# A GRU's input projection in eight chunks of 32 steps instead of four of 64, its products spread evenly behind the steps

**Profiler page.** How to read it: one execution, slowest core, us unless ns; L and a number is a source line. 1 busy time by engine, 2 the same in 40 slices (tenths; PEclk the granted TensorE clock), 3 DMA queues, 4 the chain that set the end, 5 groups by cost and what they waited for, 6 DMA issues and landing times. The chain is left out here.

```text
span 1854.4 us, 76207 instructions
## 1 busy us (share of the span) xinstructions
PE 1626.7 (88%) x31467; PEld 1189.2 (64%) x31467; DVE 1175.4 (63%) x4213; ACT 912.7 (49%) x3261; POOL 601.3 (32%) x1805
## 2 busy tenths in 40 slices
PE   6999999999999989997389983788888788699999
PEld 2788888888888889997256642345555555444444
DVE  4677777767777778887745437565556666474231
ACT  4444455445545455554435446267666767532130
POOL 0233333323333334333445434133233233481000
PEclk9898989989899975555589995799889889699999
DMA  7001000020000011100536434100000000040001
GB/s 281 26 5 51 4 4 28 4 102 4 5 4 5 5 50 39 56 22 23 173 113 246 131 125 155 50 1 1 0 0 0 0 0 0 1 136 14 32 1 46
DMA packets 30102, 90.27 MB, mean 49 GB/s; under 512 B 4832, under 2 KB 4960, under 8 KB 29664
## 3 DMA queue, kind: packets, MB, share of 16 engines
q1 hardware_dynamic: 23392, 64.88, 10.2%
q0 software_dynamic: 6400, 20.98, 3.4%
HBM read 66.90 MB, written 18.87 MB: 46 GB/s over the span
## 5 line engine op out<-in xcount | busy, mean ns | idle before, releaser
L353 PE MATMUL bank<-arena 128*128 128x8 f16 x12288 | 504.2, 172 | 32.5 <-DVE arena L537 27.3
L356 PE MATMUL bank<-arena 128*128 128x16 f16 x12288 | 497.9, 184 | 3.3 <-issue 3.1
L353 PEld LDWEIGHTS bank<-arena 128*128 128x128 f16 x12288 | 422.1, 99 | 85.3 <-ACT bank L441 57.0
L356 PEld LDWEIGHTS bank<-arena 128*128 128x128 f16 x12288 | 415.7, 99 | 3.8 <-issue 3.4
L616 POOL TENSOR_TENSOR arena<-arena 128x16 f32<-128x16 f32 x512 | 116.9, 228 | 589.9 <-DVE arena L541 575.4
L411 ACT ACTIVATE arena<-arena 128x16 f32<-128x16 f32 x512 | 114.2, 223 | 340.0 <-DVE arena L520 339.9
L520 DVE TENSOR_REDUCE arena<-bank 128x16 f32<-128x48 f32 x512 | 99.4, 194 | 132.6 <-PE bank L356 127.8
L531 DVE TENSOR_TENSOR_SCAN arena<-arena,bank 128x64 f32<-128x64 f32 x512 | 146.7, 286 | 20.2 <-ACT arena L411 6.0
L1879 PE MATMUL bank<-arena 128*128 128x512 f16 x704 | 152.3, 379 | 1.7 <-PEq L1400 1.7
L1435 PE MATMUL bank<-arena 128*128 128x512 f16 x576 | 144.4, 406 | 4.5 <-DVE arena L1679 4.5
L537 DVE TENSOR_TENSOR_SCAN arena<-arena 128x48 f16<-128x48 f32 x512 | 134.2, 262 | 5.9 <-ACT arena L421 0.3
(11 more groups left out here) (201 smaller groups left out, 2659.8 us busy)
## 6 DMA issues: line engine op xcount, KB each, us to landing
arena<-yrows SPq DMA_DIRECT2D x16, 512.0 KB, 3.8
arena<-in_wgu SPq DMA_DIRECT2D x8, 768.0 KB, 5.2
arena<-in_xT SPq DMA_DIRECT2D x4, 1024.0 KB, 5.4
hrows<-arena SPq DMA_DIRECT2D x16, 256.0 KB, 3.8
arena<-in_xtok SPq DMA_DIRECT2D x16, 256.0 KB, 7.9
out_y<-arena SPq DMA_DIRECT2D x16, 256.0 KB, 2.0
arena<-in_wih SPq DMA_DIRECT2D x4, 768.0 KB, 8.7
arena<-in_whh SPq DMA_DIRECT2D x4, 768.0 KB, 6.0
```

The lines of the kernel that those rows point to most:

```text
L353: mm = nc.tensor.matmul(dst[:, j * B:(j + 1) * B, 1], w, h[:, 0], start=home not in opened, stop=False, skip_group_check=True)
L356: mm = nc.tensor.matmul(dst[:, j * B:(j + 1) * B, 1:3], w, h.rearrange("p a c -> p c a"), start=home not in opened, stop=False, skip_group ...
```

**Timings so far.**

| what | value |
|---|---|
| median of the runs | 1859.44 us |
| the profiled execution's own time | 1856.18 us |
| its span | 1854.4 us |
| mean granted TensorE clock | 0.841 of 2.4 GHz |
| TensorE matmul busy | 1626.7 us, 88% |
| VectorE, ScalarE, GpSimd busy | 1175.4, 912.7, 601.3 us |
| first product of step 0 | 54.58 us |
| recurrent products (8 and 16 columns), busy | 504.2 and 497.9 us |
| projection products behind the steps, busy | 133.7 us for 432 |
| last step's first product | 867.24 us |

**Reference program.**

```python
def cell(h, x):
    gi = x @ W_ih + b_ih
    gh = h @ W_hh + b_hh
    i_r, i_z, i_n = jnp.split(gi, 3, axis=-1)
    h_r, h_z, h_n = jnp.split(gh, 3, axis=-1)
    r = jax.nn.sigmoid(i_r + h_r)
    z = jax.nn.sigmoid(i_z + h_z)
    n = jnp.tanh(i_n + r * h_n)
    h_new = (1.0 - z) * n + z * h
    return (h_new, h_new)
xs = jnp.swapaxes(inputs, 0, 1)
_, hs = jax.lax.scan(cell, initial_state, xs)
...
x = x + _L0_ffn_ref(_L0_cond_ref(cond_2048, x, ...), ...)
x = x + _L1_ffn_ref(_L1_cond_ref(x, cond_2048[:, None, :], ...), L1_ffn_w1, L1_ffn_w2, L1_ffn_w3)
```

**Patch.** A chunk is now 256 columns (32 steps), so there are eight. The first is projected ahead of step 0, ten slabs at once in halves of five banks and the last two in halves that have been read. The other seven run behind the steps of the chunk before each, four or five products behind every step; two slabs share bank 7 and are evicted together. The columns of x still come in loads of 512, but the first 512 in two loads, and their split into parts is done by 256. The six weight sums of the first quarter move from the prologue into steps, and a Sigmoid at the start of ScalarE's stream makes its table load early. The conditioning product moves from one depth per step in 32 steps to two per step in 16 steps, from step 38 of the last 64. The load of its weights moves behind the later loads of expert weights. The buffers in SBUF are laid out anew.

```diff
 TC = CH // B
+GC = 256
+NGC = NTOK // GC
+TG = GC // B
 G3 = 3 * D
...
-        m = Mem(arena, base)
+        wal = Mem(arena, base).take([3, WN // P // NCH], F32)
+        whhs = Mem(arena, base + 4 * KT * GM * P).take([2, KT, GM, P], F16)
+        m = Mem(arena, base + 8 * KT * GM * P)
+        raw = m.take([4, G3], F32)
+        loads_at = m.at
         wihs = m.take([2, KT, GM, P], F16)
-        whhs = m.take([2, KT, GM, P], F16)
-        assert m.at == base + 8 * KT * GM * P
-        gi_even = m.take([TC, 6, 2 * B], F32)
-        loads_at = m.at
         wel = Mem(arena, m.at).take([KT, 2 * D], F32)
...
         xs = m.take([2, KT, CH], F16)
-        raw_at = m.at
-        raw = m.take([4, G3], F32)
-        odd = Mem(arena, raw_at)
-        gi = [gi_even, odd.take([TC, 6, 2 * B], F32)]
-        assert odd.at <= m.at
-        wal = m.take([3, WN // P // NCH], F32)
+        gi = [m.take([TG, 6, 2 * B], F32) for _ in range(2)]
         mv = m.take([2, 2, KT * B, 3], F16)
...
         ORDER = gru_order()
-        SHIFT0 = 16
+        SHIFT0, SHIFTS = 38, 2
         SPLIT0 = 4
...
         LO_AT = {1: 0, 2: 1, 3: 2, 4: 3}
-        FILL0, EVERY = 3, 5
-        EVAC_AT = {FILL0 + EVERY * mt + EVERY - 2: mt for mt in range(GM)}
-        ABS_AT = {step + 3: mt for step, mt in EVAC_AT.items() if mt < 6}
-        assert max(EVAC_AT) < TC - 1
-
-        def filled(step):
-
-            mt, i = divmod(step - FILL0, EVERY)
-            if mt < 0 or mt >= GM or i == EVERY - 1:
-                return ()
-            return range(12 * mt + 3 * i, 12 * mt + 3 * i + 3)
+        ABS_AT = {first + 4 * i: (c, i) for c, first in enumerate((9, 41, TC + 9, 2 * TC + 9)) for i in range(6)}
+        FILLS = (5, 5, 5, 5, 4, 5, 5, 5, 5, 4, 4, 4, 4, 4, 4, 4) * 2
+        assert len(FILLS) == TG and sum(FILLS) == 12 * GM
+
+        def filled(t):
+
+            window, i = divmod(t + 1, TG)
+            if window + 1 >= NGC:
+                return window + 1, range(0)
+            return window + 1, range(sum(FILLS[:i]) if t > 0 else 0, sum(FILLS[:i + 1]))
+
+        def half_of(c):
+
+            return slice(c % 2 * GC, (c % 2 + 1) * GC)
...
         HOME = {(0, 0): 0, (1, 0): 1, (2, 0): 2, (0, 1): 3, (1, 1): 4, (2, 1): 5}
-        FIRST_BANKS = (0, 1, 3, 7)
+        FIRST_SLOTS = [(b, half) for b in (0, 1, 3, 7, 4) for half in range(2)]
...
                 sp.dma_start(wrf[:, :, :], wr).then_inc(small_in, 16)
-                sp.dma_start(xc[:, :, :], xT[:, :, 0:CH]).then_inc(x_in, 16)
+                sp.dma_start(xc[:, :, 0:GC], xT[:, :, 0:GC]).then_inc(x_in, 16)
                 for i in range(2 * KT):
...
+                sp.dma_start(xc[:, :, GC:CH], xT[:, :, GC:CH]).then_inc(x_in, 16)
                 load_w_quarter(0)
...
-                    sp.wait_ge(x_lo, c * KT)
+                    sp.wait_ge(x_lo, 2 * c * KT)
                     sp.dma_start(xc[:, :, :], xT[:, :, bass.ts(c, CH)]).then_inc(x_in, 16)
...
-                sp.wait_ge(gi_mm, NCH * GM)
-                sp.dma_start(wel[:, :, :], wemb).then_inc(we_in, 16)
                 for n in range(3, NGU + 3):
+                    if n == NGU - 1:
+                        sp.wait_ge(gi_mm, NGC * GM)
+                        sp.dma_start(wel[:, :, :], wemb).then_inc(we_in, 16)
...
-                    for group in range(GM // 4):
+                    n_first = len(FIRST_SLOTS)
+                    for k in range(KT):
+                        pe.wait_ge(x_lo, k + 1)
+                        pe.wait_ge(w_lo, k + 1)
+                        for mt in range(n_first):
+                            b, half = FIRST_SLOTS[mt]
+                            for n, (wp, xp) in enumerate(((0, 0), (0, 1), (1, 0))):
+                                mm = nc.tensor.matmul(bank[b][:, half_of(half)], wihs[:, wp, k, mt, :],
+                                                      xs[:, xp, k, half_of(0)], start=(k == 0 and n == 0 and half == 0),
+                                                      stop=(k == KT - 1 and n == 2), skip_group_check=True)
+                            if k == KT - 1:
+                                mm.then_inc(gi_mm, 1)
+                    for mt in range(n_first, GM):
+                        b, half = FIRST_SLOTS[2 * (mt - n_first)]
+
+                        pe.wait_ge(gi_evac, 2 * (mt - n_first) + 2)
                         for k in range(KT):
-                            if group == 0:
-                                pe.wait_ge(x_lo, k + 1)
-                                pe.wait_ge(w_lo, k + 1)
-                            for i in range(4):
-                                mt = 4 * group + i
-                                if k == 0 and group > 0:
-
-                                    pe.wait_ge(gi_evac, mt - 3)
-                                for n, (wp, xp) in enumerate(((0, 0), (0, 1), (1, 0))):
-                                    mm = nc.tensor.matmul(bank[FIRST_BANKS[i]][:, :], wihs[:, wp, k, mt, :], xs[:, xp, k, :],
-                                                          start=(k == 0 and n == 0), stop=(k == KT - 1 and n == 2))
-                                if k == KT - 1:
-                                    mm.then_inc(gi_mm, 1)
+                            for n, (wp, xp) in enumerate(((0, 0), (0, 1), (1, 0))):
+                                mm = nc.tensor.matmul(bank[b][:, half_of(half)], wihs[:, wp, k, mt, :],
+                                                      xs[:, xp, k, half_of(0)], start=(k == 0 and n == 0),
+                                                      stop=(k == KT - 1 and n == 2), skip_group_check=True)
+                        mm.then_inc(gi_mm, 1)
...
                     wp, xp = ((0, 0), (0, 1), (1, 0))[n]
-                    if i % 12 == 0:
+                    if i % 24 == 0:
...
                         pe.wait_ge(x_lo, c * KT + k + 1)
-                    mm = nc.tensor.matmul(bank[7][:, :], wihs[:, wp, k, mt, :], xs[:, xp, k, :],
-                                          start=(i % 12 == 0), stop=(i % 12 == 11))
+                    mm = nc.tensor.matmul(bank[7][:, half_of(mt)], wihs[:, wp, k, mt, :], xs[:, xp, k, half_of(c)],
+                                          start=(i % 24 == 0), stop=(i % 12 == 11), skip_group_check=True)
                     if i % 12 == 11:
...
                         pe.wait_ge(we_in, 16)
-                        pe.wait_ge(gi_evac, NCH * GM)
+                        pe.wait_ge(gi_evac, NGC * GM)
                     mm = nc.tensor.matmul(bank[7][:, m * B:(m + 1) * B], wel[:, k, m * P:(m + 1) * P], cond[:, k, :],
...
                 for t in range(T):
-                    c, i = t // TC, t % TC
                     step(t)
-                    if c < NCH - 1:
-                        for n in filled(i):
-                            project_part(c + 1, n)
-                    elif SHIFT0 <= i < SHIFT0 + 8 * KT:
-                        shift_part(i - SHIFT0)
+                    c, parts = filled(t)
+                    for n in parts:
+                        project_part(c, n)
+                    i = t - (NCH - 1) * TC - SHIFT0
+                    if 0 <= i < 8 * KT // SHIFTS:
+                        for n in range(SHIFTS * i, SHIFTS * i + SHIFTS):
+                            shift_part(n)
...
                 act.wait_ge(small_in, 6 * 16)
+                A.activation(fn[:, 0, 3:4], ident[:, 0:1], ACT.Sigmoid)
                 A.activation(id1[:, :], ident, ACT.Copy).then_inc(consts_done, 1)
...
                 A.activation(mv[:, 1, 0, :, 2], h0, ACT.Copy, scale=SX).then_inc(h_init, 1)
+                def high_x(c, k):
+                    A.activation(xs[:, 0, k, half_of(c)], xc[:, k, half_of(c)], ACT.Copy, scale=SX).then_inc(x_hi, 1)
+
                 for i in range(2 * KT):
...
                         for k in range(KT):
-                            A.activation(xs[:, 0, k, :], xc[:, k, :], ACT.Copy, scale=SX).then_inc(x_hi, 1)
+                            high_x(0, k)
+                act.wait_ge(x_in, 32)
+                for k in range(KT):
+                    high_x(1, k)
                 act.wait_ge(consts_done, 3)
...
-                    A.activation(B4[:, 0:4, :, 3], gi[t // TC % 2][:, t % TC, 0:4], ACT.Copy).then_inc(gi_staged, 1)
+                    A.activation(B4[:, 0:4, :, 3], gi[t // TG % 2][:, t % TG, 0:4], ACT.Copy).then_inc(gi_staged, 1)
...
-                    if t % TC == 0:
-                        act.wait_ge(gi_evac, (t // TC + 1) * GM)
-                    A.activation(B4[:, 5 + t % 2, :, 3], gi[t // TC % 2][:, t % TC, 5], ACT.Copy)
+                    if t % TG == 0:
+                        act.wait_ge(gi_evac, (t // TG + 1) * GM)
+                    A.activation(B4[:, 5 + t % 2, :, 3], gi[t // TG % 2][:, t % TG, 5], ACT.Copy)
                 def stage_z1(t):
-                    A.activation(B4[:, 4, :, 3], gi[t // TC % 2][:, t % TC, 4], ACT.Copy).then_inc(gi_tail, 1)
```

(54 more changed lines are left out.)

**Estimate beforehand.** The recurrence was taken to set the end, with TensorE fully busy in steps with input products and the prologue adding directly. 1859.4 - 15.5 - 20 = 1824, stated as 1826 us for extra collisions, range 1815 to 1843.

**After the run.** Run time went down by 1.5%.

The changed kernel takes 1831.54 us (median of 4 runs, 1827.19 to 1832.29) against 1859.16 us before: a ratio of 0.9847, 95% interval 0.9834 to 0.986, or 27.6 us less. The profiled execution took 1830.81 us with a span of 1828.9 us, 25.5 us under the span before.

What follows compares the result with a forecast made beforehand.

Steps and rivals of the forecast that it cites:

- a shorter prologue: Ahead of step 0: half the columns projected, twelve evictions from near 31 us ending near 38.5 to 39.5; 15.5 us saved.
- the steps: Recurrent steps: 224 at 3.08 take 690 us, the last 32 take 97 plus 8; 795 against 816, 20 us saved.
- 2 us kept back: Added to the sum of 1824 us for extra collisions with the weight splits, giving 1826 us.
- The strongest way to lose: Steps: thinly spread products lose the 2.4 GHz clock; steps 3.45, 83 us more, about 1905 us; slower given 0.07.
- The base: Steps with 4 or 5 products of 256 columns: 2.9 to 3.0 us each, about the chain's own 2.97 to 3.0.
- The allowance of 0.08 per step: Added in the 224 steps with products, for paired evictions and six more weight sums, making 3.08 us a step.
- The conditioning product: Last 32 steps: four float32 passes a step, 0.24 each, overflow the idle that two just filled; 8 us more.

**Why the forecast of 1826 us held, with two terms off.**

The forecast was a sum: 15.5 us from a shorter prologue, 20 us from the steps, 2 us kept back. The measured 1831.5 us lies in its range of 1815 to 1843. Direction and mechanism were right. The sizes were not: the prologue gave 20.9 us and the steps 5.4, a quarter of their forecast. That the total came within 6 us is partly luck, since the two errors have opposite signs.

**The main cause** is that the projection products now stand in time that TensorE would have idled in, at the full clock, so that half of the first chunk could leave the prologue for less than it cost there. An empty step takes 2.97 us, set by the chain from TensorE over VectorE and ScalarE back to TensorE; a step's own products take 2.46, so about 0.5 us is free in each. Three products of 512 columns (0.64) overfilled it and an empty fifth step wasted it; four or five of 256 columns (0.43 to 0.54) fill it. With the spread alone in the old kernel, 3, 2, 3, 2, 2 products instead of 3, 3, 3, 3, 0, the time fell by 18 us (ratio 0.9904), so the rest of the change adds about 11 us to it by the ratios: its steps begin 20.7 us earlier, and steps 0 to 254 take 11.9 us longer than in the old kernel with the spread. With everything but the spread, 6, 6, 6, 0 in the new kernel, it did not fall at all (ratio 1.0031), although its steps also began some 20 us earlier. So the shorter prologue pays only with the spread: bunched, the products moved out of the prologue cost as much behind the steps, or more.

**The prologue: right kind, too small.** Forecast 15.5 us, measured 20.9 (first product of step 0 at 33.73 instead of 54.58). I put the evictions' start at 31 and the end near 39. They began at 28.67: with the first load of x halved, the first weight conversion began at 9.78 instead of 11.05 us, and the evictions 1.4 us earlier than in the kernel before (that the halved load is the reason was not tested). And I added the last 24 products at 0.1 to 0.2 each to the evictions, while they ran beneath them, 2.79 us within 4.54.

**The clock: right.** The strongest way to lose was that products spread thin would not hold 2.4 GHz, at a cost of 83 us. Between 60 and 640 us the mean granted clock rose from 0.90 to 0.98, and was 0.89 when bunched again, in the windows view:

```profile
60.00:640.00 580.00, 559.46 (x17701) 0.90 0.06 20
...
60.00:640.00 580.00, 563.65 (x18586) 0.98 0.07 24
...
60.00:640.00 580.00, 553.86 (x17695) 0.89 0.07 23
```

The rows are of the kernel before, the changed one and the changed one with 6, 6, 6, 0: TensorE's busy us and products, granted clock, DMA share, GB/s. The Trainium skill, "TensorE: Matmul & The Clock Gate", section "Wait — 56ns, not 53.3ns?", has back-to-back products of N columns at N / 2.4 GHz plus about 2.5 ns. That is 0.109 us for 256 columns, an estimate from that page; the 0.108 us here (0.54 over five) agree.

**The steps: the term that failed in size.** Forecast 690 us for the 224 steps with products, measured 704 (35.13 to 739.17). The base was right, with medians of 2.97 behind four products and 3.00 behind five. The allowance of 0.08 per step, 18 us, was put on the wrong things. Paired evictions cost nothing: their steps have a median of 2.97. The weight sums took part of it, 24 steps at 3.27, 0.3 above the others, 7 us. Two things were not in the sum. Step 0 took 4.66: the granted clock was 1.0 up to 36 us and 0.5 from 36 to 39, and its ten products took 0.21 each. And TensorE stood still inside steps, mostly behind bulk loads, as if waiting for its instructions: 14.0 us up to step 223 and 2.8 in step 224. With those loads cut to 16 columns and the same instructions, this idle time fell from 16.8 to 5.8 us and the time by 9.7 us. About 12 us over the medians remain, spread over the steps, without a term of their own. The kernel before had the stalls too, 6.9 us, and gained 5.3 from the same cut, so they may take about 4.5 us of the gain, a difference that is not clear of the noise.

**The conditioning product: right, a little smaller.** Four passes a step instead of two were forecast to cost 8 us; sixteen steps of 3.41 instead of 3.04 cost 5.9. Behind the last step's first sum the profile after is 0.7 us longer; that stretch, the same code in all six kernels, took between 982.8 and 987.3 us, so this says nothing.

**Not settled:** why these stalls are longer in the changed kernel. The second quarter of the ternary weights is loaded at 130 us, behind the steps, where it was loaded at 38.6 us in the prologue before, and more products mean more instructions; which of the two counts was not separated. Neither is enough alone: the changed kernel with 6, 6, 6, 0 products has the same loads and the same number of instructions, and its idle time of this kind was 7.8 us. The old kernel with the spread alone, with the old loads and instructions, had 9.2. A TensorE that comes through its instructions with fewer other waits may meet the late ones more often; no run tests that.

**What to carry to other kernels.**

Where a recurrence leaves its matmul engine a small fixed idle time in each step, measure that idle time and size the background work to it, evenly: what fits is free, what is bunched is paid for twice, as overflow (3.10 us a step instead of 2.97) and as a fallen clock behind the empty step (0.63 us a block). Shortening a prologue by moving work behind the loop gains only as much as the loop has room for. And in a loop with a long unrolled instruction stream, look for idle time of the matmul engine without a releaser beside large loads. Spacing the loads apart is the remedy that suggests itself; here only leaving them out was measured.

**What the hardware showed that was unexpected.**

TensorE can stand still behind bulk loads with nothing in the program to wait for; that it lacks instructions is read from the instruction packet that ends 1.2 to 1.5 us before each restart. In the changed kernel it stood still for 3.35 and 2.11 us in steps 102 and 104 while 5.6 MB were in flight, and for 2.76 us behind a single 2 MB load; with the 5.6 MB cut down to 1.1 MB, the pieces were at most 1.2 us there, and the stall behind the 2 MB load stayed (2.65). The Trainium skill, "Runtime: NRT & Kernel Launch", section "Instruction fetch mechanics", says that the sequencer fetches 16 KiB blocks over its own DMA queue and that crossing a block is mostly hidden. The block size agrees (234 packets for 3.83 MB, 16.4 KB each); "mostly hidden" agrees too outside bulk loads: idle time of this kind over 0.3 us stood in 13 of 256 steps, and its four pieces over 1 us all came behind loads of 2 MB or more.

The products after such a stall ran slower too: the next five behind the stall of 3.35 us took 1.23 us instead of 0.71, and the next four behind that of 2.11 us took 1.01 instead of 0.60.
